# Flat casts, attention heads inside matmul tiles, and a first norm in place

**Profile.** The page is one execution under the profiler, slowest core; times in us unless marked ns, Lnnn a source line. Parts: engine busy times, 40 slices in busy tenths (PEclk is TensorE's granted clock), DMA queues, the critical chain, the costliest instruction groups (busy, mean ns, idle before and its releaser), DMA issues.

```text
span 1173.8 us, 19594 instructions; the slowest of 8 cores (1160.0 to 1173.8 us)
## 1 busy us (share of the span) xinstructions
PE 1048.9 (89%) x7106; PEld 585.4 (50%) x7106; DVE 434.0 (37%) x731; ACT 281.8 (24%) x487; POOL 234.3 (20%) x328
## 2 busy tenths in 40 slices
PE   5799998997999949979989978989899988897995
PEld 2344443432344313535667856654467766663442
DVE  0343434444567848410642121212212121112467
ACT  0110132432223315423632111111011111211234
POOL 7000320203001010062122221211122222235100
PEclk9999999998999979989999998999899998999998
DMA  9999999999999999768999999999999999998925
GB/s 149 168 179 164 155 181 135 131 117 149 144 174 138 148 167 169 124 188 142 168 168 179 171 185 167 180 188 215 184 233 234 195 201 220 221 208 274 196 88 200
DMA packets 99286, 205.29 MB, mean 175 GB/s; under 512 B 7601, under 2 KB 12465, under 8 KB 99186
## 3 DMA queue, kind: packets, MB, share of 16 engines
q0 software_dynamic: 78400, 165.70, 86.9%
q1 hardware_dynamic: 20786, 38.25, 11.5%
HBM read 310.61 MB, written 46.40 MB: 304 GB/s over the span
## 4 chain that ended last, share of the span: by engine, by line
PE 66%; DMA 23%; issue 3%; another core or an unknown queue 3%; DVE 2%; ACT 2%; POOL 1%; ACTq 0%; DVEq 0%; POOLq 0%; SPq 0%
PE bk L147 65%; DMA rC<-wts 11%; DMA rA<-x 4%; DMA ms<-x 3%; DMA rS<-wts 3%; DMA rE<-wts 2%; PE bk L823 1%; DVE rA L155 1%; ACT rC L151 1%; DVE rA L1416 0%; ACT ms L151 0%; ACT rB L151 0%; DVE ms L155 0%; POOL rC L1739 0%
## 5 line engine op out<-in xcount | busy, mean ns | idle before, releaser
L151 ACT ACTIVATE rC<-bk,sml 128x192 bf16<-128x192 f32 (+3 forms) x160 | 77.0, 483 | 377.6 <-PE bk L147 374.0
L147 PE MATMUL bk<-rC 128*128 128x512 bf16 (+5 forms) x928 | 155.1, 324 | 10.0 <-DMA rC<-wts 8.4
L147 PE MATMUL bk<-rD,rB 128*128 128x128 bf16 x2048 | 121.0, 221 | 10.5 <-DMA rD<-wts 8.6
L147 PEld LDWEIGHTS bk<-rD,rB 128*128 128x128 bf16 x2048 | 117.7, 99 | 16.5 <-issue 15.0
L147 PEld LDWEIGHTS bk<-rC 128*128 128x128 bf16 (+1 forms) x928 | 87.3, 99 | 71.9 <-issue 22.4
L155 DVE TENSOR_TENSOR rA<-rA,bk 128x512 f32<-128x512 f32 x64 | 43.8, 684 | 177.4 <-PE bk L147 177.4
L147 PE MATMUL bk<-rE,rC 128*128 128x512 bf16 (+1 forms) x424 | 95.6, 379 | 6.4 <-DMA rE<-wts 2.9
L147 PE MATMUL bk<-rC,rE 128*128 128x192 bf16 (+3 forms) x608 | 82.6, 293 | 4.8 <-DMA rE<-wts 4.7
L147 PE MATMUL bk<-rD,rA 128*128 128x512 bf16 x256 | 61.5, 391 | 19.0 <-DMA rA<-x 19.0
L147 PEld LDWEIGHTS bk<-rC,rE 128*128 128x128 bf16 x608 | 55.6, 98 | 28.9 <-issue 6.4
L147 PEld LDWEIGHTS bk<-rE,rC 128*128 128x128 bf16 (+1 forms) x424 | 41.2, 99 | 56.7 <-issue 12.2
(11 more groups left out here) (153 smaller groups left out, 1264.4 us busy)
## 6 DMA issues: line engine op xcount, KB each, us to landing
rE<-wts POOLq DMA_DIRECT2D x62, 512.0 KB
rC<-wts POOLq DMA_DIRECT2D x58, 512.0 KB, 22.9
wb<-wts POOLq DMA_DIRECT2D x36, 512.0 KB, 84.8
rD<-wts POOLq DMA_DIRECT2D x32, 512.0 KB, 21.9
rS<-wts POOLq DMA_DIRECT2D x30, 512.0 KB, 61.3
rA<-x POOLq DMA_DIRECT2D x16, 512.0 KB, 47.4
yd<-ms SPq DMA_DIRECT2D x16, 512.0 KB, 9.6
out<-rA SPq DMA_DIRECT2D x32, 256.0 KB, 2.7
```

The costliest lines, as they stand in the source:

```text
L147: return e.matmul(o, lt, r, start=a, stop=z, skip_group_check=skip)
L151: return e.activation(o, i, f, **kw)
```

**Old kernel.**

| quantity | value |
|---|---|
| time, median of 3 runs | 1189.47 us |
| all three runs | 1179.28, 1189.47, 1291.22 us |
| profiled execution: time and span of the slowest core | 1175.46 us and 1173.8 us |
| spans of the eight cores | 1160.0 to 1173.8 us |
| granted clock of TensorE, by core | 0.962 to 0.973 |
| busy: TensorE, VectorE, ScalarE, GpSimd | 1048.9, 434.0, 281.8, 234.3 us |
| DMA of the core | 205.29 MB, mean 175 GB/s |
| HBM, read and written | 310.61 MB and 46.40 MB, 304 GB/s |
| shares of the chain that ended last | TensorE 66%, DMA 23% |

**Computes.**

```python
q = hidden_states @ Wq.T + bq            # 2048 x 2048, 16 heads of 128
k = hidden_states @ Wk.T + bk            # 4 heads, each used by 4 query heads
v = hidden_states @ Wv.T + bv
sq = elu(q) + 1;  sk = elu(k) + 1
kv = einsum('bhsd,bhse->bhde', sk, v)
norm = einsum('bhsd,bhd->bhs', sq, sk.sum(axis=2))
attn = einsum('bhsd,bhde->bhse', sq, kv) / (norm[..., None] + 1e-6)
x = _layernorm(x + attn @ Wo.T)          # the first norm
...
h = x @ down_w + down_b                  # 2048 -> 1024
probs = softmax(x @ router_w + router_b - 1e-7 * cost);  topv, topi = top_k(probs, 2)
for k in range(2):
    for e in range(8):                   # hidden 1024, 2048, 3072, 4096, and again
        hm = h * one_hot(topi[..., k])[..., e]
        acc += gelu(gelu(hm) @ w1[e] + b1[e]) @ w2[e] + b2[e]
    out += acc * softmax(topv)[..., k]
out += 0.1 * (gelu(gelu(h) @ shared_w1 + shared_b1) @ shared_w2 + shared_b2)
out = out @ up_w + up_b + gelu(x) @ core_w + core_b
x = _layernorm(x + out)
```

**Patch.** Four things change. The staging of the nine cast blocks in HBM and the cast itself become flat rows of 4096 elements, and `wb` holds a quarter of a block in one piece. The heads (`HEAD_AT`: tile and place, 0 in the middle of a tile's matmuls and 1 behind it) and the last denominator sums move into query and output tiles. The first norm writes in place, two tiles at once for half 0 and four for half 1, and the sum S1 is taken in rows of 1024. The sum of squares S2 runs one tile behind. The means of half 1 are formed behind 8 instead of 13 of the first down steps, and a Gelu on one column is put ahead of the down projection.

```diff
@@ -56,6 +56,14 @@
 CAST_PARTS = [CAST[0:4], CAST[4:6], CAST[6:9]]
+HEAD_AT = {(16 + f, 0): f - 3 for f in range(3, 15)}
+HEAD_AT |= {(30, 1): 12, (31, 0): 13, (31, 1): 14}
+HEAD_AT |= {(32 + oc, 1): oc - 2 for oc in range(2, 14)}
+HEAD_AT |= {(46, 0): 12, (46, 1): 13, (47, 0): 14, (47, 1): 15}
 DOWN = [(0, lc) for lc in range(8)] + [(1, lc) for lc in (4, 5, 6, 7, 0, 1, 2, 3)]
@@ -183,7 +191,7 @@
     yd = nc.dram_tensor("yd", [ROWS, L], F32, kind="Internal")
-    wb = nc.dram_tensor("wb", [len(CAST), 2, 128, 4096], BF16, kind="Internal")
+    wb = nc.dram_tensor("wb", [len(CAST), 4, 128, 2048], BF16, kind="Internal")
     stx = contextlib.ExitStack()
@@ -294,14 +302,25 @@
           [msl(1024 + i * 512) for i in range(4)]]
-    S1 = [rA[:, 14336:14848], msl(4096)]
-    S2 = [rA[:, 14848:15360], msl(4608)]
+    S1 = [rA[:, 14336:15360], msl(4096, 1024)]
+    S2 = [rA[:, 15360:15872], msl(5120)]
     sqt = [msl(3072), msl(3584)]
     mean, rstd = msl(0), msl(512)
-    tmp = [msl(5120), msl(5632)]
+    pre = sb("pre", (128, 1), F32)
     def y1(th, oc):
         return rA[:, th * 8192 + oc * 512:th * 8192 + oc * 512 + 512]
+    def ys(th, oc, n):
+        return rA[:, th * 8192 + oc * 512:th * 8192 + (oc + n) * 512]
+    def over(a, n):
+        return a.unsqueeze(1).to_broadcast((128, n, 512))
+    def x2_of(th, oc):
+        return 8 + oc // 4 + 1 if th else oc // 2 + 1
     def x2b(th, oc):
@@ -360,9 +379,16 @@
         return wts.ap()[blk, q].rearrange("h p c -> p h c")
+    def wflat(blk, q, x):
+        return wts.ap()[blk, q].rearrange("h p c -> (h p c)").rearrange(
+            "(r x) -> r x", x=x)
     def wbq(blk, q):
-        return wb.ap()[CAST.index(blk), q // 2, :,
-                       (q % 2) * 2048:(q % 2) * 2048 + 2048]
+        return wb.ap()[CAST.index(blk), q]
+    def wbflat(blk, q, x):
+        return wbq(blk, q).rearrange("p c -> (p c)").rearrange("(r x) -> r x", x=x)
     def xsrc(b, q):
@@ -643,20 +669,19 @@
                        jc == 0, jc == 15)
+                if jc == 7 and (n, 0) in HEAD_AT:
+                    attn_head(0, HEAD_AT[n, 0])
             t.then_inc(s_q, 1)
...
                     kv_state(s)
+            if n == 16:
+                den_mm(0, 14)
+                den_mm(0, 15)
             if f >= 2:
                 den_mm(th, f - 2)
-            if th == 1 and f >= 1:
-                attn_head(0, f - 1)
-            if n == 15:
-                den_mm(0, 14)
-                den_mm(0, 15)
-        attn_head(0, 15)
-        den_mm(1, 14)
-        den_mm(1, 15)
+            if (n, 1) in HEAD_AT:
+                attn_head(0, HEAD_AT[n, 1])
         def ln_stats(th):
@@ -664,9 +689,9 @@
                 e.wait_ge(s_ln, 3)
-            e.wait_ge(s_s1, 15 * th + 15)
+            e.wait_ge(s_s1, 8 * th + 8)
             e.wait_ge(s_s2, 15 * th + 15)
-            mm(e, bank[6][:], matf, S1[th], True, True).then_inc(s_st, 1)
+            mm(e, bank[6][:], matf, S1[th][:, 0:512], True, True).then_inc(s_st, 1)
             mm(e, bank[7][:], matf, S2[th], True, True).then_inc(s_st, 1)
@@ -682,11 +707,19 @@
                        at(th, fc), fc == 0, fc == 15)
+                if n == 0 and fc == 4:
+                    attn_head(0, 15)
+                elif n == 0 and fc == 8:
+                    den_mm(1, 14)
+                elif fc == 7 and (32 + n, 0) in HEAD_AT:
+                    attn_head(1, HEAD_AT[32 + n, 0])
             t.then_inc(s_w, 1)
-            if th == 0:
-                attn_head(1, oc)
-            elif oc == 0:
+            if n == 0:
+                den_mm(1, 15)
+            elif n == 16:
                 ln_stats(0)
+            elif (32 + n, 1) in HEAD_AT:
+                attn_head(1, HEAD_AT[32 + n, 1])
         def down3(j0, j1):
...
@@ -753,9 +786,9 @@
             t.then_inc(s_gt, 1)
-        down3(0, 13)
+        down3(0, 8)
         ln_stats(1)
-        down3(13, 16)
+        down3(8, 16)
         for d in range(3, 8):
...
@@ -998,7 +1033,7 @@
             th, oc = i // 16, i % 16
-            e.wait_ge(s_x2, i + 1)
+            e.wait_ge(s_x2, x2_of(th, oc))
             if oc == 0:
...
@@ -1018,13 +1055,18 @@
             if th == 0:
-                head(16 + oc)
+                if (32 + n, 1) in HEAD_AT:
+                    head(16 + HEAD_AT[32 + n, 1])
             elif oc == 0:
                 ln_sqrt(0)
-            else:
-                x2_copy(oc - 1)
+            elif oc % 2 and oc > 1:
+                x2_copy(oc - 3)
+                x2_copy(oc - 2)
+        x2_copy(14)
         x2_copy(15)
         ln_sqrt(1)
+        act(e, pre[:], epsc[:], AF.Gelu)
         def down_gelu(d):
...
@@ -1218,6 +1260,8 @@
                 t.then_inc(s_kf, 1)
+            if (n, 0) in HEAD_AT:
+                head(HEAD_AT[n, 0])
             e.wait_ge(s_qr, n + 1)
@@ -1225,18 +1269,19 @@
             tt(e, sq(th, f), t1[i], t3[i], ALU.add).then_inc(s_sq, 1)
-            if th == 1 and f >= 1:
-                head(f - 1)
-            if n == 15:
+            if (n, 1) in HEAD_AT:
+                head(HEAD_AT[n, 1])
+            if n == 16:
                 rden(0)
         head(15)
-        rden(1)
         def ln_stat(th):
...
                 e.wait_ge(s_at, 32)
+            else:
+                e.wait_ge(s_x2, 8)
             e.tensor_copy(mean, bank[6][:]).then_inc(s_ln, 1)
@@ -1247,50 +1292,68 @@
         def ln1(i):
-            th, oc = i // 16, i % 16
+            th, n = (0, 2) if i < 8 else (1, 4)
+            oc = n * (i - 8 * th)
             if oc == 0:
                 e.wait_ge(s_ln, 4 * th + 4)
-            if i >= 2:
-                e.wait_ge(s_x2, i - 1)
-            tt(e, tmp[oc % 2], y1(th, oc), mean, ALU.subtract).then_inc(s_l1, 1)
+            y = ys(th, oc, n).rearrange("p (o c) -> p o c", c=512)
+            tt(e, y, y, over(mean, n), ALU.subtract).then_inc(s_l1, 1)
             e.wait_ge(s_l1, i + 1)
-            tt(e, y1(th, oc), tmp[oc % 2], rstd, ALU.mult).then_inc(s_x2, 1)
+            tt(e, y, y, over(rstd, n), ALU.mult).then_inc(s_x2, 1)
+        def sum2(th, oc):
+            e.wait_ge(s_sqr, 16 * th + oc + 1)
+            if oc == 1:
+                tt(e, S2[th], sqt[0], sqt[1], ALU.add).then_inc(s_s2, 1)
+            else:
+                e.wait_ge(s_s2, 15 * th + oc - 1)
+                tt(e, S2[th], S2[th], sqt[oc % 2], ALU.add).then_inc(s_s2, 1)
         for n in range(32):
             th, oc = n // 16, n % 16
+            if (32 + n, 0) in HEAD_AT:
+                head(16 + HEAD_AT[32 + n, 0])
             e.wait_ge(s_w, n + 1)
...
                ALU.add).then_inc(s_y, 1)
-            if oc == 1:
+            if n == 0:
+                rden(1)
+            if oc % 2 and oc > 1:
                 e.wait_ge(s_y, n + 1)
-                tt(e, S1[th], y1(th, 0), y1(th, 1), ALU.add).then_inc(s_s1, 1)
-                e.wait_ge(s_sqr, n + 1)
-                tt(e, S2[th], sqt[0], sqt[1], ALU.add).then_inc(s_s2, 1)
-            elif oc > 1:
-                e.wait_ge(s_y, n + 1)
-                e.wait_ge(s_s1, 15 * th + oc - 1)
-                tt(e, S1[th], S1[th], y1(th, oc), ALU.add).then_inc(s_s1, 1)
-                e.wait_ge(s_sqr, n + 1)
-                e.wait_ge(s_s2, 15 * th + oc - 1)
-                tt(e, S2[th], S2[th], sqt[oc % 2], ALU.add).then_inc(s_s2, 1)
+                if oc == 3:
+                    if th:
+                        e.wait_ge(s_hb, 32)
+                    tt(e, S1[th], ys(th, 0, 2), ys(th, 2, 2),
+                       ALU.add).then_inc(s_s1, 1)
+                else:
+                    e.wait_ge(s_s1, 8 * th + oc // 2 - 1)
+                    tt(e, S1[th], S1[th], ys(th, oc - 1, 2),
+                       ALU.add).then_inc(s_s1, 1)
+            if oc > 1:
+                sum2(th, oc - 1)
+            if oc == 15:
+                e.wait_ge(s_s1, 8 * th + 7)
+                tt(e, S1[th][:, 0:512], S1[th][:, 0:512], S1[th][:, 512:1024],
+                   ALU.add).then_inc(s_s1, 1)
+                sum2(th, 15)
             if th == 0:
-                head(16 + oc)
+                if (32 + n, 1) in HEAD_AT:
+                    head(16 + HEAD_AT[32 + n, 1])
             elif oc == 0:
                 ln_stat(0)
-            else:
-                ln1(oc - 1)
-        ln1(15)
+            elif oc % 2 == 0:
+                ln1(oc // 2 - 1)
+        ln1(7)
         def lgt_copy(th):
...
         ln_stat(1)
-        for i in range(16, 31):
+        for i in range(8, 12):
             ln1(i)
         lgt_copy(0)
-        ln1(31)
         lgt_copy(1)
...
@@ -1683,7 +1749,8 @@
                 for q in range(4):
-                    e.dma_start(two(wbq(blk, q)), wsrc(blk, q)).then_inc(s_cast, 16)
+                    e.dma_start(wbflat(blk, q, 4096), wflat(blk, q, 4096)
+                                ).then_inc(s_cast, 16)
         for q in range(4):
@@ -1732,9 +1799,9 @@
                     if what[0] in CAST:
```

(23 more changed lines are left out.)

**Effect.** Run time went up by 5.3%.

The change made the kernel slower: the median went from 1184.38 to 1240.21 us, 55.8 us more, at a ratio of 1.0526 with a 95% interval of 1.0469 to 1.0582. The profiled execution took 1243.48 us, with a span of 1241.7 us on its slowest core, number 7.

What follows compares the result with a forecast made beforehand. TensorE was taken as the longest worker, fed by always-busy DMA engines, with GpSimd's weight queue setting the end up to the down weights. Gains of 14, 3 and 3 us, 20 off about 1184, gave 1165 us, range 1143 to 1190.

Steps and rivals of the forecast that it cites:

- the flat casts reach the path at one place only: From query to down projection: faster casts help only TensorE's wait for the down weights, 16.7 us at most.
- the sum of 20 us: Whole kernel: 14 us from the down weights, 3 us from heads and denominators, 3 us from the first norm.
- longer rows lift the casts from 131 to about 150 GB/s: GpSimd's queue: the 36 casts, 18.9 MB in some 144 us, were to take some 18 us less.
- 14 us come off the wait for the down weights: Down projection: counted from a 16.7 us wait at most, with about 2 us of matmuls leaving the low clock.
- heads inside the tiles and the wide norm are worth 6 us: Query and output tiles: 3 us from heads and denominators once the queue is faster; first norm: 3 us.
- The reason that was given, that the queue sets the end: Up to the down weights: shorter TensorE waits from moved heads and denominators count only once the queue is faster, 3 us.
- The way to the other side: Output tiles: 16 KB rows hold the engines, residual rows land late, tiles stall, 1195 us; chance of slower 0.10.

**Why the prediction was wrong.**

The main cause of the slowdown is the flat cast. Its rows lie end to end in source and destination, so each cast of 512 KB was moved as 16 packets of 32 KB instead of 256 of 2 KB (8640 packets fewer over 36 casts). The sync queue, which brings the residual rows, passed one packet for each packet of GpSimd's queue, which carries the casts (2461 against 2465 between 160 and 290 us). Its stores of zeros took 168 us to issue instead of 76, the first residual rows came at 379 us instead of 289, and TensorE stood for 102.5 us in one wait. With only the casts put back the changed kernel took 1181.37 us (ratio to before 0.9974, interval 0.9933 to 1.0016); with only the flat casts added the old kernel took 1251.57 us (1.0565, interval 1.0499 to 1.0631). With the flat source kept and the destination rows set apart, so that a cast is 128 packets of 4 KB, the changed kernel took 1172.0 us (0.9879, interval 0.9794 to 0.9965).

The step of the prediction that failed is that the flat casts reach the path at one place only, the wait for the down weights. They reached it at a second place, the first residual rows, which the sum of 20 us put at nothing, and there they cost 102.5 us.

The DMA page of the Trainium skill, "DMA: Bandwidth & Descriptors", says in its section "Queues, rings and completion order" that a DMA engine takes turns between its queues at the granularity of packets. The counts of 2461 and 2465 agree with it. Its section "Why a DMA increments its semaphore by 16 and not by 1" says that software may split a contiguous one-dimensional transfer so that it spreads over the 16 engines. The 16 packets of each flat cast agree with that, if 64 rows that lie end to end count as one dimension; no run shows which engine took which packet.

- **That longer rows lift the casts from 131 to about 150 GB/s** failed too, and it carried the forecast: it was to take 18 of 144 us off the queue. Between 205 and 290 us the changed kernel moved 129 GB/s. The rate of that stretch was not set by the length of the pieces: with 256, 128 (the run with rows set apart) or 16 packets for a cast, the windows of 160 to 290 us moved 137, 139 and 133 GB/s, and what GpSimd's queue moved, divided by the share of the engines' time that it had, was 15.3, 15.5 and 15.4 MB. The low rate had been read as a cost of short rows, with no row that showed one, and as the rate of the casts, though 2.12 of the 11.14 MB of that window were the sync queue's. A cast landed sooner, 70.7 us after 89.1, because it took the other queue's turns: between 160 and 290 us GpSimd's queue moved 14.95 MB instead of 13.50, and the sync queue 2.24 instead of 4.27.
- **That 14 us come off the wait for the down weights.** That wait, 16.7 us on the slowest core before, did go from the changed kernel, but behind a stall in which the casts drained. With the old casts and all the rest of the change, the waits for output and down weights together were 16.7 us on the mean of the eight cores, after 15.8 before. With 128 packets for a cast both were gone on all eight cores, which agrees with this part of the path; the kernel was then 1.2% faster (interval above). The working had a slip beside it: 57 matmuls at 442 ns instead of 379 are 3.6 us, not 2.
- **That heads inside the tiles and the wide norm are worth 6 us.** Their operations did get cheaper: a norm operation took 1222 ns on 1024 columns and 2290 ns on 2048, against 693 ns on 512. The norm of both halves went from 64 operations to 24, more than the half that was counted. But the kernel with these parts alone is not measurably faster, 0.9974 of before; its interval, down to 0.9933, does not exclude 6 us. The reason that was given, that the queue sets the end up to the down weights, agrees with these waits for weights, which hardly changed.
- **The way to the other side was named with the right mechanism and the wrong size.** Rows that hold the engines longer, residual rows that land late and output tiles that stall were priced at 1195 us, for rows of 16 KB and a stall tile by tile, and left out of the sum. Two things were missed. The rows were joined, to 32 KB written and so 64 KB read for each packet. And the residual rows share their queue with 38 stores of zeros issued before them, 4864 rows of 1 KB; the last three of these stores landed only 56 to 77 us after their issue, so the rows came behind this backlog and took turns themselves. The stall was one of 102.5 us. How much of it the zero stores alone make is not shown, as no run moved them. The net cost is less, 67.9 us in the spans of the two traces and 55.8 us in the medians, because the casts finished meanwhile and later waits fell away (33 us in the two traces up to the experts).
- **The order on VectorE**, where the changed kernel forms the last denominators behind the first residual sum, was not in the prediction, and it is not the cause: with the denominators put ahead of that sum again the kernel took 1242.6 us in one run and TensorE waited 92.1 us for the sum itself.

**What to carry to other kernels.**

Where a bulk transfer runs beside small transfers that something waits for, look at the packets, not only at the bytes: a longer packet in one queue can starve another queue at nearly the same total rate. The length of the packets divided the time of the engines between the queues here: the zero stores took 76, 106 and 168 us to issue beside casts in packets of 2, 4 and 32 KB. At 4 KB they still had time to spare; at 32 KB they did not. Rows that were flat on both sides were joined here, whatever row length was written down; a padded destination row kept the packets at 4 KB and took the stall away. Before a faster transfer is counted as a gain, find a row that shows that the size of its pieces is what slows it.

**What was not expected of the hardware.**

- A DMA of 64 rows of 4096 elements left as 16 packets of 32 KB, each of which took 4.70 us (median), and the queue beside it advanced one packet at a time between them: 2461 against 2465 packets, and 2589 against 2594 in the kernel with flat casts alone.
- The rate of a stretch with casts from HBM to HBM was 133 to 139 GB/s with cast packets of 2, 4 and 32 KB alike.
- DMA engines that are busy all the time say nothing of how fairly they serve: the DMA share was 1.00 from 320 to 360 us while every compute engine stood.
